# A state-space layer beside an expert layer: scan steps in another order, and the causal mask added by a matmul

**Profile.** One profiled execution on the slowest core, in us unless ns is written; L12 is line 12 of the kernel. 1 busy time (PEld: TensorE's weight loads), 2 busy tenths in 40 slices (PEclk: granted clock), 3 DMA queues, 4 the chain that ended last, 5 costly groups with the idle time before them and its releaser, 6 DMA issues. The chain is left out here.

```text
span 3624.9 us, 44297 instructions; the slowest of 8 cores (3562.2 to 3624.9 us)
## 1 busy us (share of the span) xinstructions
PE 2836.7 (78%) x15306; PEld 1353.2 (37%) x15306; DVE 1370.3 (38%) x1388; ACT 1160.8 (32%) x1469; POOL 541.0 (15%) x465
## 2 busy tenths in 40 slices
PE   3343779999999993688787777778787885199999
PEld 3343334444444441233333333333333332044444
DVE  5554531111345553244443433333344431123333
ACT  2221112111122221445455555545565553000000
POOL 0000000000000002222222223222222310011110
PEclk7555799999999996799999999899999997599999
DMA  3220523434388886577777677667777775944442
GB/s 97 76 82 30 68 57 75 84 65 73 47 76 76 77 77 111 112 157 161 156 149 150 146 147 157 154 135 149 151 152 162 168 151 126 204 133 159 139 143 73
DMA packets 321828, 426.37 MB, mean 118 GB/s; under 512 B 165928, under 2 KB 229928, under 8 KB 316880
## 3 DMA queue, kind: packets, MB, share of 16 engines
q0 software_dynamic: 138128, 227.30, 37.9%
q1 hardware_dynamic: 171968, 162.68, 18.0%
q10 hardware_dynamic: 11520, 33.56, 2.6%
HBM read 494.70 MB, written 107.75 MB: 166 GB/s over the span
## 5 line engine op out<-in xcount | busy, mean ns | idle before, releaser
L1484 PE MATMUL psumAll<-wo_s,ygc 128*128 128x512 bf16 x2048 | 449.3, 382 | 73.8 <-DMA ygc<-ygt 73.8
L686 PE MATMUL psumAll<-wz,xnTb 128*128 128x512 bf16 x2048 | 457.0, 386 | 48.2 <-ACT z L759 48.1
L1138 PE MATMUL psumAll<-xgT,wring 128*128 128x512 bf16 x1920 | 476.4, 405 | 14.4 <-DVE xgT L1293 11.6
L1153 PE MATMUL psumAll<-wring,hT 128*128 128x512 bf16 x1920 | 482.0, 397 | 5.0 <-ACT hT L1229 2.1
L662 PE MATMUL psumAll<-xnTb,wx 128*128 128x512 bf16 x2176 | 470.0, 379 | 1.2 <-ACT z L759 1.2
L785 DVE SCALAR_TENSOR_TENSOR cacc<-psumAll,convw_s,cacc 128x2047 f32<-128x2047 f32 (+2 forms) x102 | 239.5, 2348 | 246.4 <-ACT cacc L730 239.3
L1484 PEld LDWEIGHTS psumAll<-wo_s,ygc 128*128 128x128 bf16 x2048 | 200.2, 98 | 322.4 <-issue 87.1
L686 PEld LDWEIGHTS psumAll<-wz,xnTb 128*128 128x128 bf16 x2048 | 201.8, 99 | 301.4 <-issue 71.2
L662 PEld LDWEIGHTS psumAll<-xnTb,wx 128*128 128x128 bf16 x2176 | 212.8, 98 | 258.3 <-issue 2.1
L1138 PEld LDWEIGHTS psumAll<-xgT,wring 128*128 128x128 bf16 x1920 | 192.1, 103 | 266.8 <-issue 89.6
L1153 PEld LDWEIGHTS psumAll<-wring,hT 128*128 128x128 bf16 x1920 | 180.7, 101 | 226.6 <-issue 62.8
(11 more groups left out here) (195 smaller groups left out, 2996.0 us busy)
## 6 DMA issues: line engine op xcount, KB each, us to landing
ysl<-yst SPq DMA_DIRECT2D x240, 128.0 KB
wx<-winT POOLq DMA_DIRECT2D x34, 512.0 KB, 9.0
xt<-x SPq DMA_DIRECT2D x16, 1024.0 KB, 4.8
wz<-winT POOLq DMA_DIRECT2D x8, 2048.0 KB, 23.6
zs<-z SPq DMA_DIRECT2D x128, 128.0 KB, 1.8
xts<-xt SPq DMA_DIRECT2D x32, 512.0 KB, 8.6
xq<-xts SPq DMA_DIRECT2D x64, 256.0 KB
zq<-zs SPq DMA_DIRECT2D x64, 256.0 KB
```

What stands on the lines that cost most here:

```text
L686: m = e.matmul(pb[tt % 2][:, :], self.xnT[:, k, tt * 128:(tt + 1) * 128], wb[:, k], start=(k == 0), stop=(k == KT - 1))
L1138: m = e.matmul(pb[u % 2][:, 0:SB], w[:, d], xgT[:, d], start=(d == 0), stop=(d == KT - 1))
L1153: m = e.matmul(pb[2 + u % 2][:, :], hT[:, j * SB + i * 128:j * SB + (i + 1) * 128], w[:, j % 4], start=(j == 0), stop=(j == 7))
L1484: m = e.matmul(pb[n % 4][:, :], ygc[b][:, j * 128:(j + 1) * 128], wslice(dsl)[:, j * 512:(j + 1) * 512], start=(j == 0), stop=(j == 31))
```

**Old kernel.**

- time, median of 3 runs: 3639.23 us (3636.31 to 3689.3)
- the profiled execution's own time: 3626.44 us
- its span on the slowest core (core 5): 3624.9 us
- spans of the eight cores: 3562.2 to 3624.9 us
- mean granted TensorE clock of the cores: 0.901 to 0.909
- busy, share of the span: TensorE, VectorE, ScalarE, GpSimd: 78%, 38%, 32%, 15%
- mean bandwidth of the core's DMA: 118 GB/s

**Computes.**

```python
def segsum(x):                       # x: ..., CHUNK
    cs = jnp.cumsum(x, axis=-1)
    d = cs[..., :, None] - cs[..., None, :]
    return jnp.where(tril_mask, d, -jnp.inf)

def mixer(xn):                       # 64 heads of 64, state 128
    z, xBC, dt = split(xn @ in_proj_w.T)
    x, B, C = split(silu(causal_conv(xBC)))
    dt = softplus(dt + dt_bias)
    X, Adt = x * dt, dt * A          # A = -exp(A_log)
    L = exp(segsum(Adt))             # within a chunk
    Y_diag = einsum('bcln,bcsn,bhcls,bcshp->bclhp', C, B, L, X)
    Y_off = (C @ state carried over from earlier chunks) * exp(A_cum)
    y = Y_diag + Y_off + x * D
    y = norm_w * (y * rsqrt(mean(y * y) + eps) * silu(z))
    return y @ out_proj_w.T

def experts(xn):                     # top-2 of 8, softmaxed scores
    h = silu(xn @ Wup[e].T + bup[e])
    return sum_e score_e * (h @ Wdown[e].T + bdown[e])

out = x + mixer(xn) + experts(xn)
```

**Modification.** The items of the scan come in another order: x of step p+1, its dec 0, yoff of step p, dec 1, yt of step p-1, dec 2, yd of p, dec 3, st of p. Before each dec's matmul a second one, identity times a constant tile with -1e30 on the non-causal part, starts the accumulation in bank 5, and ScalarE takes Exp of the bank at once, a quarter at a time; the Relu pass and its tile are gone. The xg transposes write banks 0 and 1 (those of the up projections) in place of bank 4. The first chunk has no yoff: its first four steps copy where others add, so the two memsets of the state are gone. Left out below are the semaphores' renumbering and the constant's loading.

```diff
@@ -876,12 +877,12 @@
         total = sum(cost[u[0]] for u in units)
         items = []
         for p in range(-1, NI + 1):
-            if p + 1 < NI:
-                items += [("x", p + 1, 0)] + [("dec", p + 1, k) for k in range(4)]
-            if 0 <= p < NI:
-                items += [("yoff", p, 0), ("yd", p, 0), ("st", p, 0)]
-            if p >= 1:
-                items.append(("yt", p - 1, 0))
+
+            now = ["x", "dec0", "yoff", "dec1", "yt", "dec2", "yd", "dec3", "st"]
+            for name in now:
+                i = p + {"x": 1, "d": 1, "y": 0, "s": 0}[name[0]] - (name == "yt")
+                if 0 <= i < NI and not (name == "yoff" and i < 4):
+                    items.append((name[:3], i, int(name[3])) if name[0] == "d" else (name, i, 0))
         if not INTERLEAVE:
...
         XD = ring("XD", 2, [128, 1024], BF16)
-        Dq = ring("Dq", 2, [128, 1024], F32)
+        mask = self.sb("mask_s", [128, 4 * CH], BF16, st)
         Mq = ring("Mq", 2, [128, 2048], BF16)
...
@@ -966,6 +965,7 @@
         s_ygs = [self.sem(f"ygT_stored{b}") for b in range(2)]
         xc = Count("Xc", "XD", "Xd")
         tx16 = pb[4][:, :].bitcast(BF16)
+        up16 = [pb[n][:, :].bitcast(BF16) for n in range(2)]
         NST4 = 4 * NST
         LAST = NI - 4
 
...
@@ -1112,20 +1111,21 @@
                 if turn[0] is not None:
                     e.wait_ge(turn[0][0], turn[0][1])
 
-            e.wait_ge(s_pat, 64)
-            e.wait_ge(s_set, 2)
+            e.wait_ge(s_pat, 80)
             for kind, a, k in plan:
                 if kind == "xg":
                     n = a * NST + k // 2
                     q = n % NXG
                     e.wait_ge(s_xg[q], 16 * (n // NXG + 1))
-                    tx_free()
+                    if a * 2 * NST + k >= 2:
+                        e.wait_ge(s_tre, a * 2 * NST + k - 1)
+                    if a >= 1:
+                        e.wait_ge(s_silu, 8 * a)
                     for j in range(8):
                         d = (k % 2) * 8 + j
-                        t = e.transpose(tx16[:, j * 128:(j + 1) * 128],
+                        t = e.transpose(up16[k % 2][:, j * 128:(j + 1) * 128],
                                         xg[q][:, d * 128:(d + 1) * 128], self.id16[:, :])
                     t.then_inc(s_tr, 1)
-                    turn[0] = (s_tre, a * 2 * NST + k + 1)
                 elif kind == "up":
                     n = a * 16 + k
                     u = a * 8 + k
@@ -1166,26 +1166,28 @@
                     e.wait_ge(s_dl[a % 2], 16 * (a // 2 + 1))
                     e.wait_ge(s_dr[a % 2], 16 * (a // 2 + 1))
                     if a * 4 + k >= 1:
-                        e.wait_ge(s_rel, a * 4 + k)
+                        e.wait_ge(s_exp, a * 4 + k)
+                    e.matmul(pb[5][:, :], self.id16[:, :], mask[:, :], start=True, stop=False)
                     e.matmul(pb[5][:, :], dl[a % 2][:, :],
-                             dr[a % 2][:, k * 512:(k + 1) * 512], start=True,
+                             dr[a % 2][:, k * 512:(k + 1) * 512], start=False,
                              stop=True).then_inc(s_dec, 1)
                 elif kind == "yoff":
                     c, q = a // 4, a % 4
-                    if a >= 4:
-                        e.wait_ge(s_p16, a - 3)
-                    if a >= 1:
-                        if a - 1 < LAST:
-                            e.wait_ge(s_pa, a)
-                        else:
-                            e.wait_ge(s_ev2, a)
+                    e.wait_ge(s_p16, a - 3)
+                    if a - 1 < LAST:
+                        e.wait_ge(s_pa, a)
+                    else:
+                        e.wait_ge(s_ev2, a)
                     for n in range(2):
                         m = e.matmul(pb[6 + n][:, :], self.ct[:, c * CH:(c + 1) * CH],
                                      P16[:, q * 1024 + n * 512:q * 1024 + (n + 1) * 512],
                                      start=True, stop=True)
                     m.then_inc(s_yoff, 1)
                 elif kind == "yd":
-                    e.wait_ge(s_ev1, a + 1)
+                    if a >= 4:
+                        e.wait_ge(s_ev1, a - 3)
+                    elif a >= 1:
+                        e.wait_ge(s_pa, a)
                     e.wait_ge(s_xc, xc(a, "XD"))
                     e.wait_ge(s_m, a + 1)
                     for n in range(2):
...
@@ -1239,21 +1241,15 @@
                     if a >= 2 and a - 2 < LAST:
                         sl = slice((a - 2) % 4 * 1024, ((a - 2) % 4 + 1) * 1024)
                         e.wait_ge(s_pa, a - 1)
-                        e.wait_ge(s_yoff, a - 1)
+                        if a - 2 >= 4:
+                            e.wait_ge(s_yoff, a - 5)
                         e.activation(P16[:, sl], P32[:, sl], AF.Copy).then_inc(s_p16, 1)
                 elif kind == "dec":
-                    g = a * 2 + k // 2
                     e.wait_ge(s_dec, a * 4 + k + 1)
-                    if k % 2 == 0 and g >= 2:
-                        e.wait_ge(s_exp, g - 1)
-                    e.activation(Dq[g % 2][:, (k % 2) * 512:(k % 2 + 1) * 512], pb[5][:, :],
-                                 AF.Relu, scale=-1.0).then_inc(s_rel, 1)
-                    if k % 2 == 1:
-                        e.wait_ge(s_rel, a * 4 + k + 1)
-                        if a >= 2:
-                            e.wait_ge(s_yd, a - 1)
-                        e.activation(Mq[a % 2][:, (k // 2) * 1024:(k // 2 + 1) * 1024],
-                                     Dq[g % 2][:, :], AF.Exp, scale=-1.0).then_inc(s_exp, 1)
+                    if a >= 2:
+                        e.wait_ge(s_yd, a - 1)
+                    e.activation(Mq[a % 2][:, k * 512:(k + 1) * 512], pb[5][:, :],
+                                 AF.Exp).then_inc(s_exp, 1)
                 elif kind == "st":
                     e.wait_ge(s_ev2, a + 1)
                     if a >= 1:
...
@@ -1268,15 +1264,13 @@
 
 
         def vector(e):
-            e.memset(P32[:, :], 0.0).then_inc(s_set, 1)
-            e.memset(P16[:, :], 0.0).then_inc(s_set, 1)
 
             def by_head(x):
                 return x.rearrange("p (h q) -> p h q", h=16)
...
@@ -1291,7 +1285,8 @@
                     if a >= 1:
                         e.wait_ge(s_up, 8 * a)
                     e.tensor_copy(xgT[:, g * 8:(g + 1) * 8, i * 128:(i + 1) * 128],
-                                  tx16.rearrange("p (j c) -> p j c", j=8)).then_inc(s_tre, 1)
+                                  up16[g].rearrange("p (j c) -> p j c", j=8)
+                                  ).then_inc(s_tre, 1)
                 elif kind == "x":
                     e.wait_ge(s_xtr, a + 1)
                     if a >= 2:
@@ -1302,6 +1297,9 @@
                     e.wait_ge(s_dful, 16)
                     e.tensor_tensor(XD[a % 2][:, :], tx16, dfull[:, sl],
                                     ALU.mult).then_inc(s_xc, 1)
+                elif kind == "dec" and k == 1 and 1 <= a <= 4:
+
+                    times_g(a - 1)
                 elif kind == "dec" and k == 0:
                     e.wait_ge(s_xc, xc(a, "Xc"))
                     if a >= 2 and a - 2 < LAST:
@@ -1309,27 +1307,33 @@
                     e.tensor_tensor(by_head(Xd[a % 2][:, :]), by_head(Xc[a % 2][:, :]),
                                     self.dstok[:, hd].unsqueeze(2).broadcast_to([128, 16, PP]),
                                     ALU.mult).then_inc(s_xc, 1)
-                elif kind == "dec" and k == 3 and a == 0:
-                    times_g(a)
                 elif kind == "yoff":
-                    e.wait_ge(s_yoff, a + 1)
-                    if a >= 2:
-                        e.wait_ge(s_sq, a - 1)
-                        e.wait_ge(s_yg, a - 1)
+                    e.wait_ge(s_yoff, a - 3)
+                    e.wait_ge(s_sq, a - 1)
+                    e.wait_ge(s_yg, a - 1)
                     e.tensor_tensor(by_head(yv[a % 2][:, :]), by_head(pall[:, 3072:4096]),
                                     self.eatok[:, hd].unsqueeze(2).broadcast_to([128, 16, PP]),
                                     ALU.mult).then_inc(s_ev1, 1)
-                    if a + 1 < NI:
-                        times_g(a + 1)
+                    times_g(a)
                 elif kind == "yd":
+                    if a < 4:
+                        if a >= 2:
+                            e.wait_ge(s_sq, a - 1)
+                            e.wait_ge(s_yg, a - 1)
+                        e.wait_ge(s_yd, a + 1)
+                        e.tensor_copy(yv[a % 2][:, :], pall[:, 3072:4096]).then_inc(s_ev2, 1)
+                        continue
                     e.wait_ge(s_yd, a + 1)
-                    e.wait_ge(s_ev1, a + 1)
+                    e.wait_ge(s_ev1, a - 3)
                     e.tensor_tensor(yv[a % 2][:, :], pall[:, 3072:4096], yv[a % 2][:, :],
                                     ALU.add).then_inc(s_ev2, 1)
                 elif kind == "st":
```

(21 more changed lines are left out.)

**Estimate beforehand.** The prediction took TensorE to bound the combined stage: 3639 - 160 (main waits) - 25 (smaller waits and the stretch before 1600 us) + 54 (mask matmul) - 25 (clock) = 3483 us; predicted 3480 us, range 3405 to 3560.

**Outcome.** Run time went down by 6.6%.

The changed kernel takes 3418.74 us (median of 4 runs, 3415.91 to 3422.7) where the kernel before took 3654.22 us in the same comparison: 0.9345 of the time, 95% interval 0.9265 to 0.9425. The profiled execution has a span of 3419.3 us on its slowest core (core 3), against 3624.9 us.

What follows compares the result with a forecast made beforehand.

Steps and rivals of the forecast that it cites:

- TensorE bounds the combined stage: Combined stage: TensorE busy 1120 of 1400 us, nearly all of the other 280 short waits on shared PSUM banks.
- About 185 us of waits go: TensorE's waits, mostly combined stage: some 160 us of the main kinds, 25 more for smaller ones and the stretch before 1600 us.
- the listed kinds: TensorE's waits: dec on Relu 84.8 us, st behind yd 46.5, yd on yoff's eviction 28.3, bank 4 transposes 27.0 and 26.4; together 213.
- the two that the sum counted: Two waits of transposes sharing bank 4, 27.0 and 26.4 us in the prediction.
- xg's move out of bank 4: Bank 4 transposes: the wait of xg on x loses its cause; counted within the 213 us, no term of its own.
- The mask costs about 54 us on TensorE: Mask matmul before each dec: 256 of them add about 0.21 us each, 54 us on the bounding engine.
- More table loads on ScalarE bring waits back: ScalarE's alternating Exp and Silu: 65 pairs of loads to about 115, some 130 us more; some waits return, hence 75%.
- The strongest way to the other side: Table loads make ScalarE release bank 5 and up banks late: about 3730 us; slower by over 2% had chance 0.04.
- A better clock gives 25 us: Combined stage: fewer gaps raise TensorE's granted clock from 0.95 of full, counted as 25 us saved.

**Why the prediction held, and where it was too small.**

The main cause of the measured gain is the order of the scan's items. With the Relu pass kept on both sides and nothing else touched, the new order alone takes the kernel from 3577.26 to 3373.78 us, and the combined stage from 1503.5 to 1284.2 us in the mean of the cores. Of these 219 us, 174 are idle time of TensorE (274.3 to 100.1) and 45 are busy time (1229.2 to 1184.1). The separate banks for the gathered tokens' transposes come second, and the mask matmul is a loss. In mean stage lengths, taken in these steps, 1554.9 - 51 (banks and the trimmed first chunk) - 219 (order) + 63 (mask matmul for Relu) = 1348; in other steps the shares differ, as the banks are worth 91 us to the finished kernel (1439.0 us of stage with the old bank, 1347.6 without).

- *TensorE bounds the combined stage, and its idle time is short waits on shared PSUM banks.* Right. The change left TensorE's busy time as it was (1250.6 to 1247.7 us) and took idle time from 304.2 to 99.8 us; that is the whole gain of 207 us in the stage.

- *About 185 us of waits go.* Right, 204 measured. The forecast took 75% of the listed kinds together, and they did not go alike. Three kinds went nearly to nothing: st behind yd (54.5 to 4.7 us on the slowest cores), yd behind yoff (30.1 to none listed), and the waits on bank 4 (the two that the sum counted, 28.6 and 27.0, to none listed). The fourth, dec behind dec, only halved, 94.3 to 49.0 us.

- *xg's move out of bank 4 counted as a part of the same sum.* Its share was underrated: with the transposes put back into bank 4 and all else as changed, the kernel took 3516.19 us, 97 us more. The order cannot part xg from x and yt, since xg belongs to the other list that is woven in.

- *The mask costs about 54 us on TensorE.* Right in kind and near in size: against the new order with the Relu, busy time is 64 us higher and idle time the same. With each mask matmul issued twice the busy time rose by 47 us again, the idle time fell by 18, and the kernel took 35 us more.

- *More table loads on ScalarE bring waits back.* Right. The loads came, 65 pairs to 106, a little under the 115 forecast. TensorE idles as long with 106 pairs (99.8 us) as with the 66 of the new order with the Relu (100.1), but that hides parts that offset each other; a mask matmul itself takes some idle time away, as the doubled one showed. By the timelines of the slowest cores, ScalarE was loading a table in 18.0 of the 49.0 us for which dec waited in the changed kernel, and in 2.0 of 42.7 us with the Relu. The other way round, ScalarE was held by stores of expert outputs in 6.3 us of dec's waits in the changed kernel and in 20.7 us with the Relu. What the loads alone are worth no run took apart.

- *The strongest way to the other side: ScalarE, held up by table loads, frees bank 5 too late, about 3730 us.* This did not happen in the new order, and it did in the old one: with the mask matmul and the old order the kernel took 3737.54 us. The number of loads was not the cause, 71 pairs against 64 with the Relu in the old order; their place was. The Relu freed the bank without a load of its own, the Exp has one ahead of it after each Silu. From the Relu to the mask, in the old order, the waits of dec rose from 119.1 to 183.9 us, and the time in them in which ScalarE was loading a table from 28.4 to 91.8 us, which is nearly the whole rise.

- *A better clock gives 25 us.* This is the term that was mis-sized. The busy time is unchanged with 64 us of mask in it, so all else in it shrank by some 66 us. The up and down projections, the same work before and after, are 37 us of that (476.4 and 482.1 us before, 458.1 and 463.0 after, on the slowest cores), with the granted clock of the stage at 0.97 for 0.95. For the rest the sum had no term, and no run took it apart. An estimate: 219 waits became 77, and a matmul of 512 columns lasts 0.38 us where the next, with no wait between, starts after 0.22, so each of 142 waits that went takes some 0.16 us of uncovered tail with it, 23 us in all.

Put together, the forecast of 3483 us was too high by 13 us for its starting time (3639 us, the profiled execution took 3626), by 19 for the waits and by 41 for the busy time, and too low by 10 for the mask: 3420 us, in rough agreement with the 3418.74 measured.

Of what is left of the waits of dec, the table loads make the larger part that the trace shows. The changed kernel, ScalarE, then TensorE, on core 3:

```profile
2244.74 1.28 ACT L1231 ACT_TABLE_LOAD   x1 [9.77 <-PE psumAll L1138]
2246.04 0.69 ACT L1231 ACTIVATE hT<-psumAll,bup 128x512 bf16<-128x512 f32 x1
2246.74 1.28 ACT L1251 ACT_TABLE_LOAD   x1
2248.04 0.60 ACT L1251 ACTIVATE Mq<-psumAll 128x512 bf16<-128x512 f32 x1
...
2248.78 0.38 PE L1170 MATMUL psumAll<-mask_s,id 128*128 128x512 bf16 x1 [3.03 <-ACT Mq L1251]
```

A load, the Silu of an up projection, a load, the Exp: dec waited 3.03 us for it, and eight of its 28 waits are of this length and kind. Another source is stores:

```profile
2217.92 0.60 ACT L1238 ACTIVATE yst<-psumAll 128x512 bf16<-128x512 f32 x1 [4.65 <-DMA ysl<-yst]
2218.42 0.59 ACT L1251 ACTIVATE Mq<-psumAll 128x512 bf16<-128x512 f32 x1
...
2219.15 0.38 PE L1170 MATMUL psumAll<-mask_s,id 128*128 128x512 bf16 x1 [3.20 <-ACT Mq L1251]
```

ScalarE stood for 4.65 us on the store of an earlier expert output; the Exp came behind it in the same order, and dec waited 3.20 us for the Exp. Over the stage ScalarE's wait for these stores grew from 11.5 us (5 times) to 101.2 us (33 times), and the DMA share from 0.71 to 0.85:

```profile
ACT yst L1238 <- DMA ysl<-yst: 101.2, 33, 7.2
```

No run tried to take either away.

The spans of the profiled executions give 3419.3 / 3624.9 = 0.943, just above the interval of the measured ratio, since the profiled execution of the kernel before was shorter than its timed runs in that comparison (3626.44 us against 3636.31 to 3689.3). Of the 235 us between the two medians, the traces account for 206.

**What to carry to other kernels.**

Where engines run one list in order and a resource is written, read out and written again, look at what stands between the two writers in the list: here a new order of the same items was worth 219 us, and the change of the computation that came with it lost 63. Reordering within one list does not part it from the list that it is woven into; those pairs need a resource of their own. Work put on the bounding engine to spare one with slack must be priced by itself, since the gain of the rest of the change hides it. Where an instruction frees a shared bank, look at what stands right ahead of it: here an Exp with its table load in place of a Relu without one put 63 us more of loading into the waits of the old order. And when waits go, the bounding engine's busy time can fall with them, here by some 66 us that the mask then took up.

**What the runs showed of the hardware.**

The granted clock of TensorE fell after one short wait and rose again. The changed kernel, core 3, four stretches:

```profile
2225.00:2235.00 10.00, 10.00 (x63) 4.86 (x61) 7.30 (x9) 5.50 (x9) 3.84 (x4) 1.00 0.87 180
2235.00:2238.00 3.00, 0.10 (x2) 0.00 (x0) 2.86 (x3) 0.00 (x0) 2.73 (x2) 0.86 1.00 275
2238.30:2243.80 5.50, 5.50 (x14) 1.86 (x14) 0.00 (x0) 0.00 (x0) 0.94 (x1) 0.50 1.03 193
2245.00:2249.00 4.00, 0.97 (x10) 0.55 (x9) 0.00 (x0) 3.96 (x5) 0.94 (x1) 1.00 0.57 105
```

TensorE was busy throughout at 2.4 GHz (1.00), stood still for some 3 us, worked the next 5.5 us at 1.2 GHz (0.50), and was back at 2.4 GHz after that. The up projection behind this gap of 3.11 us took 6.45 us in place of 3.62, so the gap cost nearly as much again as it lasted. Not every such gap does: after one of 3.03 us that ended at 2248.78 the granted clock stayed at 1.00, and the next up projection took 3.63 us.

A matmul of 512 columns behind one with the same weights starts after 0.22 us, and the expert matmuls, with new weights each, also run at 1.89 us for eight. In and out of the decay matmul, whose weights have 51 rows, it was 0.31 us each time. The Trainium skill, "TensorE: Matmul & The Clock Gate", section "Back-to-back issue gap", gives 518 cycles for 512 columns as the gap of a matmul by itself, 0.216 us at 2.4 GHz, with which the 0.22 us agree; the some 131 ns that the same section gives as sustained do not agree with any row shown here. Which property of the decay matmul makes the 0.09 us is not told by these runs.

A table load takes 1283 ns in every row. The Trainium skill, "ScalarE: Activation LUTs", section "What ACT_TABLE_LOAD costs", gives the same 1283 ns and adds a drain of about 1380 ns to each switch; in the trace of the changed kernel, in the lines of core 3 from 2246.04 us above, there is none to be seen. The load begins 0.01 us after the Silu ends, and the Exp follows it at 0.02 us.
